# An 8-core Macaron transformer block: other queue for two weight loads, other engine for the transposes of the score maxima

### What does this kernel compute?

```python
# x: 16 x 512 x 128, 16 heads of 8, FF = 512; all float32
x = x + 0.5 * ffn(layernorm(x), W1, b1, W2, b2)
x = x + attention(layernorm(x), wq, bq, wk, bk, wv, bv, wo, bo)
x = x + 0.5 * ffn(layernorm(x), W1, b1, W2, b2)

def ffn(x, W1, b1, W2, b2):          # ternary(w): round(w / mean|w|) clipped to -1, 0, 1
    h = gelu(x @ ternary(W1).T + b1)
    return h @ ternary(W2).T + b2

def attention(x, ...):
    scores = q @ k.T / sqrt(16)       # per head, 512 x 512
    return softmax(scores) @ v, heads joined, then @ wo.T + bo
```

### What was edited?

The two weight loads are issued by ScalarE, ahead of its first table load, and no longer by SyncE between the loads of x and of the constants. The maxima of a pair are transposed by VectorE in two 64x32 pieces, straight from `m_stage` to `m_turned`, after the reduction four units after the first of the pair; each piece comes out in 32x32 blocks, so two smaller transfers put them into `q_rows`. TensorE's transposes, ScalarE's copies and the places of both in the ring are gone, for the last pair too. In the drain the turn and the output projection of A and several `weighted` and FFN steps stand in other places, and one VectorE statistics step is put after another residual.

```diff
-TURN = 6
+FLIP = 4
-    M_IN = 16
+    BLOCK = 32
+    M_IN = 16 * 2
-        m_stage = sb("m_stage", [P, 2, 2 * PARTS * T], F32R)
-        m_turned = sb("m_turned", [2 * PARTS * T, 2, P])
+        m_stage = sb("m_stage", [P, 2, BLOCK], F32R)
+        m_turned = sb("m_turned", [P // 2, 2, 2, BLOCK])
+        ring = [(u, s) for u in range(UNITS) for s in range(2)]
+        def max_transfer(e, v, n):
+            g, hh = divmod(v, PAIRS)
+            to = q_rows[MAX_ROWS, g, hh, :].bitcast(F32).rearrange("r (j h n i) -> r j h n i", j=T, h=2, i=BLOCK)
+            e.dma_start(to[:, :, :, n, :], m_turned[n * BLOCK:n * BLOCK + 2 * PARTS * T, v % 2, :, :]).then_inc(m_in[v % 2], 16)
@@ SyncE
-                e.dma_start(q_rows[MAX_ROWS, g, hh, :].bitcast(F32).rearrange("r (j l) -> r j l", l=P),
-                            m_turned[:, v % 2, :]).then_inc(m_in[v], 16)
+                e.wait_ge(m_flipped, v + 1)
+                for n in range(2):
+                    max_transfer(e, v, n)
             load_x(A)
             load_x(B)
-            e.dma_start(w1_raw[:, :], w1).then_inc(w_in[0], 16)
-            e.dma_start(w2_raw[:, :], w2).then_inc(w_in[1], 16)
@@ ScalarE
+            e.dma_start(w1_raw[:, :], w1).then_inc(w_in[0], 16)
+            e.dma_start(w2_raw[:, :], w2).then_inc(w_in[1], 16)
             e.wait_ge(set_up, 2)
             table_of(ACT.Gelu)
...
-                e.activation(m_turned[:, v % 2, :], ring_bank(n)[0:2 * PARTS * T, 0:P], ACT.Copy).then_inc(bank_used, 1)
@@ VectorE
+            def flip_max(v):
+                e.wait_ge(m_low, v + 1)
+                if v >= 2:
+                    wait_max(e, v - 2)
+                for h in range(2):
+                    i = e.transpose(m_turned[:, v % 2, h, :], m_stage[h * P // 2:(h + 1) * P // 2, v % 2, :].bitcast(F32))
+                i.then_inc(m_flipped, 1)
...
                     reduce_scores(index)
+                    v, after = divmod(index - FLIP, UNITS_OF_PAIR)
+                    if v >= 0 and after == 0:
+                        flip_max(v)
...
-            e.tensor_copy(m_turned[:, LAST_PAIR % 2, :], s_pair[0][0:2 * PARTS * T, 1, 0:P]).then_inc(last_max_out, 1)
+            flip_max(LAST_PAIR)
...
             att_residual_piece(0, st_bank[0])
+            att_residual_piece(1, st_bank[1])
             statistics_piece(0)
-            att_residual_piece(1, st_bank[1])
@@ TensorE
-                e.transpose(ring_bank(n)[0:2 * PARTS * T, 0:P], m_stage[:, v % 2, :].bitcast(F32), ident[:, :])\
-                    .then_inc(bank_filled, 1)
...
             shifted(UNITS - 8, 1)
+            shifted(UNITS - 7, 0)
+            turn_attn(A, s_pair[0][:, 0, :])
             weighted(GROUPS - 2, 2)
-            e.wait_ge(s_used, len(taken))
-            e.wait_ge(m_low, LAST_PAIR + 1)
-            e.transpose(s_pair[0][0:2 * PARTS * T, 1, 0:P], m_stage[:, LAST_PAIR % 2, :].bitcast(F32), ident[:, :])\
-                .then_inc(last_max_turned, 1)
-            shifted(UNITS - 7, 0)
             shifted(UNITS - 7, 1)
             shifted(UNITS - 6, 0)
             shifted(UNITS - 6, 1)
-            turn_attn(A, s_pair[0][:, 0, :])
             shifted(UNITS - 5, 0)
+            weighted(GROUPS - 2, 3)
+            project_out(A, s_pair[0][:, 1, :])
             shifted(UNITS - 5, 1)
-            weighted(GROUPS - 2, 3)
-            e.wait_ge(last_max_out, 1)
-            project_out(A, s_pair[0][:, 1, :])
             shifted(UNITS - 4, 0)
             shifted(UNITS - 4, 1)
+            turn_o(GROUPS - 2, s_pair[0][:, 0, :])
             shifted(UNITS - 3, 0)
-            turn_o(GROUPS - 2, s_pair[0][:, 0, :])
...
             weighted(GROUPS - 1, 0)
-            weighted(GROUPS - 1, 1)
             shifted(UNITS - 1, 0)
             shifted(UNITS - 1, 1)
+            weighted(GROUPS - 1, 1)
```

More of the change, by code:

```diff
@@ L172, in build @@
         k_first, q_first = sem("k_first"), sems("q_first", PAIRS)
-        rows_in, m_in = sems("rows_in", GROUPS), sems("m_in", GROUPS * PAIRS)
+        rows_in, m_in = sems("rows_in", GROUPS), sems("m_in", 2)
         rows_clear = sems("rows_clear", NB)
         s_ps, s_used = sem("s_ps"), sem("s_used")
-        last_max_turned, last_max_out = sem("last_max_turned"), sem("last_max_out")
-        m_high, m_low = sem("m_high"), sem("m_low")
+        m_high, m_low, m_flipped = sem("m_high"), sem("m_low"), sem("m_flipped")
         bank_filled, bank_used, pv_done = sem("bank_filled"), sem("bank_used"), sem("pv_done")
@@ L192, in turned_at, with place @@
             return g if g >= 0 and rest == 0 else None
[L194 to L201, removed]
+        ring = [(u, s) for u in range(UNITS) for s in range(2)]
+        def place(u, s):
+            return 2 * u + s
         taken, score_place = [], {}
@@ L212, in score_bank @@
             return s_pair[n % 2]
-        drain = place["scores", UNITS - LEAD, 0]
+        drain = place(UNITS - LEAD, 0)
         drain_banks = [st_bank[(drain + n) % ST_BANKS] for n in range(ST_BANKS)] + [s_pair[1][:, s, :] for s in range(2)]
@@ L227, in build, with wait_max @@
         HALF = slice(0, L // 2), slice(L // 2, L)
+        def wait_max(e, v):
+            e.wait_ge(m_in[v % 2], M_IN * (v // 2 + 1))
+        def max_transfer(e, v, n):
+            g, hh = divmod(v, PAIRS)
+            to = q_rows[MAX_ROWS, g, hh, :].bitcast(F32).rearrange("r (j h n i) -> r j h n i", j=T, h=2, i=BLOCK)
+            e.dma_start(to[:, :, :, n, :], m_turned[n * BLOCK:n * BLOCK + 2 * PARTS * T, v % 2, :, :]).then_inc(m_in[v % 2], 16)
         block = ctx.enter_context(nc.Block())
@@ L372, in split_max @@
                 if v >= 2:
-                    e.wait_ge(bank_filled, place["max", v - 2] + 1)
-                stage = m_stage[:, v % 2, :].rearrange("p (s t j) -> p s t j", s=2, t=PARTS)
+                    e.wait_ge(m_flipped, v - 1)
+                stage = m_stage[:, v % 2, 0:2 * PARTS * T].rearrange("p (s t j) -> p s t j", s=2, t=PARTS)
                 e.tensor_copy(stage[:, :, 0, :], row_max[:, v % 2, :, :]).then_inc(m_high, 1)
@@ L515, in o_out @@
                     e.activation(o_sb[:, cols], shared[:, cols], ACT.Copy).then_inc(o_out_done, 1)
[L517 to L525, removed]
+            parts_high(B, att[B].k_ps, k_parts, bk_c, att[B].k_hi, st_bank[1])
+            whole_out(B, 1, st_bank[1])
+            whole_out(B, 2, shared)
+            for n, (u, s) in enumerate(ring):
                 exponential(n, u, s)
@@ L760, in ffn_residual_piece @@
                 e.scalar_tensor_tensor(r, bank[:, HALF[0]], 0.5, r, ALU.mult, ALU.add).then_inc(last.done, 1)
-            e.wait_ge(last_max_turned, 1)
-            e.wait_ge(m_in[LAST_PAIR - 2], M_IN)
-            e.tensor_copy(m_turned[:, LAST_PAIR % 2, :], s_pair[0][0:2 * PARTS * T, 1, 0:P]).then_inc(last_max_out, 1)
+            flip_max(LAST_PAIR)
             attn_out(A, s_pair[0][:, 0, :])
@@ L950, in shifted @@
                 if kt == 0 and s == 0:
-                    e.wait_ge(m_in[v], M_IN)
-                n = place["scores", u, s]
+                    wait_max(e, v)
+                n = place(u, s)
                 ring_free(n)
@@ L966, in weighted @@
                         e.wait_ge(o_out_done, 2 * g)
-                e.wait_ge(bank_used, place["scores", UNITS_OF_GROUP * g + UNITS_OF_PAIR + kt, 1] + 1)
+                e.wait_ge(bank_used, place(UNITS_OF_GROUP * g + UNITS_OF_PAIR + kt, 1) + 1)
                 cols = slice(half * L // halves, (half + 1) * L // halves)
@@ L1058, in _ @@
                 u = k - LEAD
[L1059 to L1062, removed]
+                turned = turned_at(k)
                 if u >= 0:
@@ L1070, in _ @@
                 if turned is not None:
-                    if turns_max:
-                        turn_max(v)
                     turn_o_between(turned)
@@ L1125, in _ @@
             turn_attn_piece(0, st_bank[2])
-            hidden_high(A, second, range(3, 4))
             hidden_low(A, second, range(1, 2))
             turn_attn_piece(1, shared)
+            hidden_high(A, second, range(3, 4))
             project_out_piece(0, st_bank[0])
-            ffn_out(A, second, in_one(st_bank[2]), (0,), range(0, 1))
             project_out_piece(1, st_bank[1])
             hidden_low(A, second, range(2, 3))
+            ffn_out(A, second, in_one(st_bank[2]), (0,), range(0, 1))
+            ffn_out(A, second, in_one(st_bank[2]), (0,), range(1, 2))
             hidden_low(A, second, range(3, 4))
-            ffn_out(A, second, in_one(st_bank[2]), (0,), range(1, 2))
             ffn_out(A, second, in_one(st_bank[2]), (0,), range(2, 3))
@@ L1141, in _ @@
             ffn_out_piece(0, st_bank[1], range(1, 2))
+            ffn_out_piece(0, st_bank[1], range(2, 3))
             hidden_piece(1, last.h_ready)
-            ffn_out_piece(0, st_bank[1], range(2, 3))
             ffn_out_piece(0, st_bank[1], range(3, 4))
```

### What did one profiled run look like?

One profiled execution on the slowest core, in us unless ns is written; L12 is line 12 of the kernel. 1 busy time (PEld: TensorE's weight loads), 2 busy tenths in 40 slices (PEclk: granted clock), 3 DMA queues, 4 the chain that ended last, 5 costly groups with the idle time before them and its releaser, 6 DMA issues.

```text
span 142.5 us, 3032 instructions; the slowest of 8 cores (141.6 to 142.5 us)
## 1 busy us (share of the span) xinstructions
PE 135.4 (95%) x1060; PEld 75.8 (53%) x1060; DVE 108.6 (76%) x187; ACT 107.4 (75%) x221; POOL 50.2 (35%) x85
## 2 busy tenths in 40 slices
PE   4969999998999999999999999999999999999992
PEld 4958997565544334434334344344344335359891
DVE  0874446996999999999999899899899525558711
ACT  4079347699798888888988889789789599765460
POOL 7839689876676622412110100101101100602500
PEclk9999999999999999999999999999999999999999
DMA  3940000103133323231132230000000000000012
GB/s 119 229 152 0 5 0 9 44 18 94 37 82 77 92 45 70 72 87 37 45 93 55 64 77 18 2 7 0 2 2 5 2 2 2 2 5 0 0 74 74
DMA packets 4551, 6.41 MB, mean 45 GB/s; under 512 B 1112, under 2 KB 1976, under 8 KB 4536
## 3 DMA queue, kind: packets, MB, share of 16 engines
q1 hardware_dynamic: 4536, 6.22, 16.9%
HBM read 1.78 MB, written 0.52 MB: 16 GB/s over the span
## 4 chain that ended last, share of the span: by engine, by line
PE 86%; ACT 4%; DMA 4%; DVE 2%; issue 1%; SPq 1%; DVEq 0%
PE shared L974 25%; PE st_bank L955 19%; PE s_pair L924 11%; PE st_bank L828 5%; DMA h<-in_w 4%; PE st_bank L834 3%; PE s_pair L985 3%; PE st_bank L1046 3%; PE shared L828 3%; PE st_bank L944 2%; PE s_pair L800 2%; PE s_pair L806 1%; ACT xn L428 1%; PE shared L844 1%; PE s_pair L955 1%; PE s_pair L1038 1%
## 5 line engine op out<-in xcount | busy, mean ns | idle before, releaser
L670 DVE TENSOR_REDUCE row_max<-s_pair 128x2 f32<-128x1024 f32 x64 | 77.0, 1224 | 6.2 <-PE s_pair L924 4.7
L499 ACT ACTIVATE probs<-st_bank 128x512 f32<-128x512 f32 x122 | 66.1, 602 | 11.2 <-PE st_bank L955 8.4
L955 PE MATMUL st_bank<-q_rows,k_rows 64*128 64x512 f32 x122 | 44.7, 451 | 0.3 <-ACT probs L499 0.3
L924 PE MATMUL s_pair<-k_rows,q_rows 64*128 64x512 f32 x128 | 43.3, 452 | 0.2 <-DVE k_rows L616 0.2
L974 PE MATMUL shared<-probs,v_aug 128*32 128x256 f32 (+1 forms) x456 | 38.8, 417 | 0.0
L955 PEld LDWEIGHTS st_bank<-q_rows,k_rows 64*128 64x128 f32 x122 | 18.8, 184 | 22.3 <-ACT probs L499 15.8
L375 POOL CAST m_stage<-row_max 128x8 fp32r<-128x8 f32 x16 | 3.1, 191 | 57.7 <-DVE row_max L670 57.7
L974 PEld LDWEIGHTS shared<-probs,v_aug 128*32 128x32 f32 x456 | 9.2, 108 | 18.7 <-ACT probs L499 12.2
L924 PEld LDWEIGHTS s_pair<-k_rows,q_rows 64*128 64x128 f32 x128 | 17.0, 184 | 3.1 <-issue 1.3
L422 ACT ACTIVATE h<-s_pair,const 128x512 f32<-128x512 f32 x12 | 7.6, 690 | 5.1 <-PE s_pair L806 2.8
L314 POOL TENSOR_TENSOR rstd<-var_eps,minus_half 128x4 f32<-128x4 f32 x5 | 5.1, 1026 | 11.2 <-DVE var_eps L583 11.1
(11 more groups left out here) (144 smaller groups left out, 171.5 us busy)
## 6 DMA issues: line engine op xcount, KB each, us to landing
q_rows<-q_parts SPq DMA_DIRECT2D x28, 64.0 KB, 2.0
k_rows<-k_parts SPq DMA_DIRECT2D x28, 64.0 KB, 2.0
const<-in_consts SPq DMA_DIRECT2D x1, 640.0 KB, 7.0
res<-in_x SPq DMA_DIRECT2D x2, 256.0 KB, 3.3
h<-in_w SPq DMA_DIRECT2D x2, 256.0 KB, 5.9
q_rows<-m_turned SPq DMA_DIRECT2D x16, 8.0 KB
out<-res SPq DMA_DIRECT2D x1, 256.0 KB, 2.0
out<-res SPq DMA_DIRECT2D x2, 128.0 KB, 1.7
```

What stands on the lines that cost most here:

```text
L499: e.activation(probs[:, v % PROB_SLOTS, kt, s, :], ring_bank(n)[:, :], ACT.Exp, scale=SCALE)\
L670: e.tensor_reduce(row_max[:, v % 2, :, t], score_bank(n)[:, :, :], AX.X, ALU.max).then_inc(s_used, 1)
L924: i = e.matmul(score_bank(n)[:, s, :], q_rows[rows, g, hh, t * P:(t + 1) * P], k_rows[rows, g, hh, :], start=True, stop=True)
L955: e.matmul(ring_bank(n)[:, :], k_rows[rows, g, hh, kt * P:(kt + 1) * P], q_rows[rows, g, hh, :], start=True, stop=True).then_inc(bank_fill ...
```

### How long did it take before?

| | before |
|---|---|
| time, median of 3 | 144.06 us (144.01 to 144.14) |
| the profiled execution's own time | 144.28 us |
| its span in the trace, slowest core | 142.5 us (cores: 141.6 to 142.5) |
| TensorE busy | 135.4 us, 95% |
| VectorE busy | 108.6 us, 76% |
| ScalarE busy | 107.4 us, 75% |
| chain that ended last | TensorE 86%, ScalarE 4%, transfers 4%, VectorE 2% |

### What happened to the run time?

New time over old: 1.040, so slower.

The changed kernel takes 149.91 us (median of 6 runs, 149.42 to 151.3), beside 144.16 us for the kernel before on the same chip: a ratio of 1.040 (95% interval 1.035 to 1.045). It is 5.75 us slower, where 2.8 us less were forecast.

The account below looks back on a forecast made before the run. The prediction took TensorE to set the attention loop's pace, with VectorE following at short gaps. Its terms, 2.0 + 0.3 - 0.3 + 0.5 + 0.3 = 2.8 us, took 144.06 to 141.3 us, between 139.9 and 143.3.

Parts of the forecast that it names:

- An earlier issue of the weights: Kernel start: weights move perhaps 1 us earlier, but x shares the transfer engines and its normalisation soon limits: about 0.5 us gained.
- The loop was to give back about 2.0 us: Attention loop: nine transposes leave TensorE units without a turn of attention outputs, giving back 0.2 to 0.26 us each.
- six just ahead of a turn of attention outputs: Attention loop: six transposes stand just before a turn, where TensorE gains little; about 0.3 us together.
- 0.3 us for VectorE: Attention loop: VectorE's two transposes, assumed 0.2 us a pair, are caught up over four units but take back about 0.3 us.
- the prediction's way to a slower end: Attention loop: transposes over 0.6 us a pair make VectorE set the pace, ending at 145.5 us; chance of slower 0.09.
- The reordered drain: Drain: earlier turn and projection of A shorten the path to the second FFN by about 0.3 us; ScalarE's 1.05 us gap stays.

### Why was the prediction wrong?

The main cause of the slowdown is the move of the two weight loads to ScalarE's queue. In the kernel before, that move alone cost 4.15 us (148.32 beside 144.17 us); with the loads put back and the rest of the change kept, the kernel took 146.53 us instead of 149.91 us. It makes x late, which cost one core about 1.6 us by itself, and on some cores TensorE then loses its clock, which cost 2.5 us more. The 2.4 us that stayed with the loads put back come from the attention loop: VectorE has no room for the transposes, and TensorE, which now waits for it, can lose its clock there too.

**An earlier issue of the weights was to give about 0.5 us at the start: this step failed, and it decided the outcome.** It cost 4.15 us instead. The prediction knew that x shares the transfer engines, but took x's landing as fixed. Before, the weights stood behind x on one queue, and the statistics of B started at 5.0 to 5.8 us on the eight cores, with x there in time. With two queues x and the weights flow side by side: the weights land up to 2.9 us earlier, which helps nobody, and both loads of x land later. VectorE has the statistics of A and then of B ahead of A's normalisation and of the weights' thresholds, so everything waits for x. On the slowest core it could start with A at 6.49 us, on the slowest core of before at 3.96 us; x of B then came at 6.3 to 8.3 us on the eight cores, and VectorE waited 0.3 to 0.8 us more for it. The Trainium skill says in "DMA: Bandwidth & Descriptors", section "Issuing engines are not separate DMA queues", that DMAs of several engines "interleave with each other" on the same 16 DMA engines and that issuing from more than one saves only the sequencer's time. The traces agree: on the slowest core the two 256 KB loads of x took 6.3 us to land instead of 3.3 us.

**What was not forecast at all: the clock of TensorE.** While x is late TensorE has nothing to do, and on some cores the granted clock then falls to 1.2 GHz for the first FFN. In one execution of the changed kernel two cores had x of B at the same time, 8.04 and 8.07 us; the one that lost the clock ended at 147.4 us, the one that kept it at 144.9 us, so the clock is worth 2.5 us. The kept core in turn lies 1.6 us above a core with x of B at 6.33 us (143.3 us), which is the price of the late x. The Trainium skill's page "TensorE: Matmul & The Clock Gate", Part 1, says that the gate between the two clocks follows how busy TensorE has recently been, and that its watch "doesn't reset when your kernel starts". The traces agree with the first: each fall came behind a stretch in which TensorE was less busy. The second would let equal gaps end differently, as they did here; no run tested it. Two timeline rows of the changed kernel, of the core that kept its clock and of the core that lost it, show the idle time just before:

```profile
9.88 1.11 PE L792 MATMUL shared<-ident,xn 128*128 128x128 f32 x4 [1.67 <-DVE xn L581]
```

```profile
9.84 1.24 PE L792 MATMUL shared<-ident,xn 128*128 128x128 f32 x4 [1.26 <-DVE xn L581]
```

The core with the longer gap kept the clock, so the gap makes the fall possible and does not fix it. In every execution of the changed kernel several of the eight cores lost their clock somewhere, and the slowest core is the metric. With 8 warm-up products instead of 2 ahead of the turn of the normalised x, the clock stayed there on all cores in one trace and on seven of eight in another.

**The loop was to give back about 2.0 us: that step failed too.** The prediction counted 15 transposes taken from TensorE, nine of them in plain units for 2.0 us and six just ahead of a turn of attention outputs for 0.3 us, and took off 0.3 us for VectorE. A unit of TensorE that had held a transpose did fall from 1.49 to 1.23 us. But VectorE had almost no room: its pair of transposes takes 0.35 us from its start to the next reduction, not 0.2 us, and the reductions behind it catch up only 0.06 to 0.09 us each. The prediction saw rightly that the turn starts only 0.10 us after VectorE frees its bank, but let that limit six transposes only. By the rows it limits all of them, since each group of two pairs has such a turn: TensorE saves two transposes in a group (0.52 us) and now waits 0.49 us at the turn, where it did not wait before. A group took 10.98 us instead of 10.94 us, and from the first reduction to the last reciprocal the loop took 85.5 us instead of 84.7 us (cores at full clock, weights loaded as before): 0.8 us lost, of which about 0.5 us lie ahead of the first turn. VectorE sets the pace: with every transpose done twice, the kernel took 5.6 us more, about as much as 15 further pairs take. In one trace TensorE also waited once, 0.37 to 0.69 us on three cores, for the transfer of the turned maxima; its cause was not tested. VectorE setting the pace was the mechanism of the prediction's way to a slower end, which asked for over 0.6 us a pair; 0.35 us were enough.

**The loop has a clock loss too.** In its opening, before the first product with V, TensorE now waits for VectorE and is busy 1.4 to 1.7 us in 2 us from 40 to 44 us, where it had been busy 2.0 us before. On one to three cores of an execution (weights loaded as before) the clock then fell to 1.2 GHz, and such a core ended about 2 us later (144.6 beside 142.5 us). With two products of ones, whose result is overwritten, put into each of four units there, no core lost the clock in any of four executions and the time fell from 146.53 to 145.76 us (from 1.017 to 1.009 of before), the products' own cost included.

**The reordered drain was to give 0.3 us: right in size.** From the last reciprocal of the loop to the end the kernel took 31.5 us instead of 31.8 us, and ScalarE's wait of about 1 us near its beginning stayed, as forecast. This rests on traces alone; the drain order was not run by itself.

The costs are not a plain sum: 4.15 us for the loads alone and 2.4 us for the rest give 6.5 us, and 5.75 us were measured. The metric takes the worst core, and a core need not lose its clock in both places. What stays open is why x is later on some cores than on others (6.3 to 8.3 us in one execution), and what exactly decides on which core the clock falls.

### What carries over to other kernels?

A load moved to another queue can take the transfer engines from the loads that stood ahead of it, as it did here: find out first which landing the engines wait for, and keep that one alone in front. Work taken from a busy TensorE was worth nothing here, as the engine that got it had no more room than TensorE had, and a TensorE that began to wait could lose its clock, which here cost 2 to 2.5 us on each core it struck. On eight cores look at their spread before any line of the page: a loss that strikes only one of them is in the metric.

### What did the runs show of the hardware?

- The granted clock fell to 1.2 GHz on some cores behind an idle gap of 1.26 us, and in the loop's opening behind a stretch in which TensorE was busy 1.60 us of 2. On seven other cores of that execution TensorE was busy 1.54 to 1.60 us in the same stretch and 1.36 to 1.51 us in the next, and the clock stayed at 1.00. Behind a gap of 1.67 us another core kept 2.4 GHz.
- With the two loads of x on one queue and the two of the weights on another, the cores fared differently: x of B landed anywhere from 6.3 to 8.3 us in one execution, where one queue alone had it on all eight cores by 5.8 us.
- A 64x32 float32 transpose of VectorE took 0.203 us (mean of 32), and a pair held up the queue for 0.35 us, whereas TensorE's transpose of a pair's maxima held up its own for 0.26 us.
